# Graph kernel, second pass: the order of VectorE's three stacks and of the next group's small products

## What was changed

In a turn of the second pass, VectorE's wait for the rows of the next group stays where it was. Before, `uvec` and `tval` of the next group came behind the wait, then the first stack, then the two sums, then the second and third stack. Now the three stacks come behind the wait, and then `uvec`, `tval` and the two sums. No instruction is added or taken away.

```diff
-            def gathered2(g, r, k_):
-
-                eng.wait_ge(s_gat[1][r], 16 * TILE_G * k_)
+            def gathered2(g, r):
+
                 rv = rows[r][:, :].rearrange("p (t f) -> p t f", f=RT)
...
                 last.then_inc(s_red[1], 1)
                 if not last_group(g):
-                    gathered2(g + 1, (r + 1) % RING, k_ + (r + 1) // RING)
+                    eng.wait_ge(s_gat[1][(r + 1) % RING], 16 * TILE_G * (k_ + (r + 1) // RING))
                 if not first(g, 1):
-                    stack(1, g - 1, 1 - b, [0])
+                    stack(1, g - 1, 1 - b)
                 if not last_group(g):
+                    gathered2(g + 1, (r + 1) % RING)
                     gathered2_sums(g + 1, (r + 1) % RING)
-                if not first(g, 1):
-                    stack(1, g - 1, 1 - b, [1, 2])
-            gathered2(0, 0, 1)
+            eng.wait_ge(s_gat[1][0], 16 * TILE_G)
+            gathered2(0, 0)
             gathered2_sums(0, 0)
```

## What the kernel has to compute

```python
rhat = edge_vec / (jnp.linalg.norm(edge_vec, axis=-1, keepdims=True) + 1e-12)
sh1 = rhat * float(np.sqrt(3.0))
...
w = _edge_weights(edge_attr, fc1_w1, fc1_b1, fc1_w2, fc1_b2)
wa = w[:, :NS * NS].reshape(E, NS, NS)
wb = w[:, NS * NS:].reshape(E, NV, NS)
s = s0[dst]
v = v0[dst]
path_a = jnp.einsum('ei,eij->ej', s, wa)
path_b = jnp.einsum('eic,ec,eij->ej', v, sh1, wb) * float(1.0 / np.sqrt(3.0))
msg = (path_a + path_b) * float(1.0 / np.sqrt(NS + NV))
node1 = _seg_mean(msg, src, N)
return _bn_scalar(node1, bn1_gs, bn1_bs)
```

## Where the time went without the edit

| what | value |
| --- | --- |
| time, median of 3 runs | 4136.02 us (4133.83 to 4138.2) |
| the profiled execution's own time | 4139.28 us |
| its span | 4137.2 us |
| VectorE (DVE) busy | 3692.2 us, 89% of the span |
| TensorE (PE) matmul busy | 3723.5 us, 90% |
| ScalarE (ACT) busy | 3154.2 us, 76% |
| GpSimd (POOL) busy | 2949.2 us, 71% |
| chain that ended last, by engine | POOL 39%, PE 32%, issue 15%, DVE 10%, DMA 3% |

### One profiled run, no edit

How to read it: one execution, slowest core, us unless ns; L and a number is a source line. 1 busy time by engine, 2 the same in 40 slices (tenths; PEclk the granted TensorE clock), 3 DMA queues, 4 the chain that set the end, 5 groups by cost and what they waited for, 6 DMA issues and landing times.

```text
span 4137.2 us, 87821 instructions
## 1 busy us (share of the span) xinstructions
PE 3723.5 (90%) x22594; PEld 2275.4 (55%) x22594; DVE 3692.2 (89%) x10412; ACT 3154.2 (76%) x7709; POOL 2949.2 (71%) x2900
## 2 busy tenths in 40 slices
PE   7999999999997777777767789999999989999997
PEld 5777777777774333333333345555555545555554
DVE  8999999999998999999999877787778778888887
ACT  7999999999996898888888745455455557777776
POOL 6666666666663777777777567777777757777776
PEclk9999999999998889999999899999999999999999
DMA  3222222222221112111111111111111111111111
GB/s 70 46 45 45 46 44 45 46 45 45 45 44 38 37 41 41 39 41 40 41 40 40 33 50 19 19 19 17 19 19 19 16 37 27 25 26 26 25 25 16
DMA packets 219731, 144.96 MB, mean 35 GB/s; under 512 B 71049, under 2 KB 218927, under 8 KB 219537
## 3 DMA queue, kind: packets, MB, share of 16 engines
q0 software_dynamic: 92544, 37.95, 9.8%
q1 hardware_dynamic: 94688, 79.34, 7.0%
q10 hardware_dynamic: 32432, 26.95, 2.2%
HBM read 111.87 MB, written 32.12 MB: 35 GB/s over the span
## 4 chain that ended last, share of the span: by engine, by line
POOL 39%; PE 32%; issue 15%; DVE 10%; DMA 3%; ACT 1%; DVEq 0%; SPq 0%; ACTq 0%; POOLq 0%
POOL rows L419 28%; PE PS L477 20%; POOL rows L461 10%; PE PS L504 6%; DMA rows<-y_d,cidx_i 2%; PE PS L493 2%; PE PS L482 2%; DVE ysb L1445 1%; PE PS L641 1%; DVE prod L1403 1%; DVE prod L1178 1%; DVE ysb L1455 1%; DVE stk L1162 1%; DVE msg L1320 1%; DVE hids L1531 0%
## 5 line engine op out<-in xcount | busy, mean ns | idle before, releaser
L477 PE MATMUL PS<-low,stk 128*116 128x392 bf16 (+1 forms) x7272 | 1421.6, 345 | 271.8 <-DVE stk L1162 271.5
L477 PEld LDWEIGHTS PS<-low,stk 128*116 128x116 bf16 (+1 forms) x7272 | 819.9, 124 | 730.8 <-DVE stk L1162 373.9
L419 POOL DMA_INDIRECT rows<-in_x,ysb x808 | 847.3, 1049 | 407.5 <-DVE prod L1178 219.2
L419 POOL DMA_INDIRECT rows<-row_d,ysb x808 | 794.9, 984 | 299.5 <-issue 245.0
L419 POOL DMA_INDIRECT rows<-y_d,cidx_i x708 | 716.1, 1011 | 261.3 <-issue 209.1
L461 POOL DMA_INDIRECT rows<-y_d,cidx_i x568 | 587.9, 1035 | 200.8 <-issue 171.5
L1178 DVE TENSOR_TENSOR prod<-PS,rows 128x640 f32<-128x640 f32 x808 | 627.5, 819 | 23.5 <-PE PS L504 4.2
L1162 DVE TENSOR_TENSOR stk<-high,part 128x464 bf16<-128x464 bf16 (+1 forms) x1212 | 463.0, 410 | 0.2
L787 ACT ACTIVATE ldist<-k,s_lo 128x392 bf16<-128x392 f16 x808 | 436.1, 610 | 8.7 <-DVE ysb L1091 1.3
L641 PE MATMUL PS<-low,stk 128*128 128x392 bf16 x2448 | 421.4, 330 | 16.7 <-DVE stk L1455 16.5
L641 PE MATMUL PS<-ysb 128*128 128x392 bf16 x2400 | 412.1, 330 | 6.9 <-DVE ysb L1455 6.9
(11 more groups left out here) (234 smaller groups left out, 6715.4 us busy)
## 6 DMA issues: line engine op xcount, KB each, us to landing
hid_d<-hids ACTq DMA_DIRECT2D x404, 64.0 KB
hids<-hid_d SPq DMA_DIRECT2D x202, 128.0 KB
attr<-in_attr SPq DMA_DIRECT2D x202, 112.0 KB
rows<-y_d,cidx_i POOLq DMA_INDIRECT x1276, 2.4
rows<-in_x,ysb POOLq DMA_INDIRECT x808
rows<-row_d,ysb POOLq DMA_INDIRECT x808
hi_r<-srow_d SPq DMA_DIRECT2D x85, 128.0 KB, 3.2
key_r<-srow_d SPq DMA_DIRECT2D x60, 112.0 KB, 2.8
```

The costliest lines, as they stand in the source:

```text
L419: eng.indirect_dma_start(rows[r][:, u * (width + room) + room:(u + 1) * (width + room)], None, table, bass.IndirectOffsetOnAxis(idx[:, g * ...
L477: last = mm(PS[0:cols, ACC + half, 0:LO8], stk[b][:, part_, u * cols:(u + 1) * cols], low[b][:, u, half * LO8:(half + 1) * LO8], start=Fal ...
```

## Measured

New time over old: 0.9977, so close to no change.

| | before | after |
| --- | --- | --- |
| time, median | 4135.08 us | 4126.62 us |
| ratio, 95% interval | | 0.9977 (0.9969 to 0.9985) |
| span of the profiled execution | 4137.2 us | 4122.9 us |
| GpSimd busy in the second pass's gathers (808 issues) | 794.9 us | 784.8 us |
| start of the first gather issue of the second pass | 1311.82 us | 1311.51 us |

The kernel became 8.5 us faster. The table, its rows from the third on read from the two traces, says where: up to the 31st group the gathers gained 1.2 us (1.47 us, of which they had 0.31 us at their start), then they gained evenly, 9.0 us more by the pass's last issue.

A forecast was written before the change was run, and what follows sets the result against it. The prediction took GpSimd's gathers to set the turn at 5.10 us, with 0.35 us of VectorE slack. Its terms summed to 0, plus up to 2.5 us, with an unsigned issue-length term: 4135 us, range 4115 to 4152.

The forecast's parts named there:

- Gathers set the turn; stacks that are ready sooner buy nothing: Second pass: gathers set a 5.10 us turn; third stack ending about 0.45 us earlier helps only TensorE and ScalarE, buying nothing.
- The first stack no longer fills the gap between `uvec`, the first product on the landed rows, and its sum: VectorE between `uvec` and its sum: a stall of at most 0.1 us, inside the slack of 0.35 us a turn.
- The early turns, in which VectorE has extra work and no slack: Some 25 early turns, VectorE without slack: the stall there would cost at most 2.5 us.
- The issues' length may move, sign unknown: GpSimd's gather issues, mean 0.973 us: stacks shift against them, an unsigned term, from 4113 us to 4153 us.
- within 0.2%: Whole kernel: time within 0.2% of before, chance 0.54, against 0.26 faster and 0.20 slower.
- No stretched issue at all would save 23 us: Gather issues all at 0.94 us: some 175 turns save 4 x 0.033 us each, 23 us, giving 4113 us.
- The other way: stacks in one run stretch one issue in every turn: One gather issue a turn stretched to 1.17 us: mean 0.998 us, 0.10 us a turn more, 4153 us.

## Looking back

### Why the time came out inside the range, and which step of the prediction missed

The main cause, outright: in the second pass GpSimd's indirect gathers set the turn, and an issue that begins while VectorE runs an operation with two SBUF inputs is held up until about that operation's end. The new order puts fewer issue starts into the stacks, the three products that spread the message parts (0.42 us each): 79 of 633 between 1500 and 2300 us, against 157 of 626. The mean issue fell from 0.973 to 0.959 us, four issues a turn, some 175 turns: 9.8 us, beside a measured gain of 8.5 us (0.9977, 0.9969 to 0.9985). With the stacks replaced by an operation of the same length at the same place that reads one input from PSUM, the mean issue was 0.944 us in the old order and 0.946 us in the new one, and the two orders were equal (0.9946 and 0.9949 of the kernel before).

What the prediction said, point by point:

- *Gathers set the turn; stacks that are ready sooner buy nothing.* Right. With a plain copy in place of the gathers the old order took 4040.97 us and the new one 4089.5 us: the turn shortened by up to half a microsecond once the issues were gone, and without them the new order was the slower one. With the PSUM input, where the gathers still set the turn, the order made no difference.
- *The first stack no longer fills the gap between `uvec`, the first product on the landed rows, and its sum; the stall is at most 0.1 us and hides in VectorE's slack of 0.35 us a turn.* It hid, but the term was mis-sized. From the start of `uvec` to the start of `rest`, the subtraction that opens the next turn, stacks left out, VectorE took 0.46 us before and 0.54 us after in most turns, as estimated. Two costs were not seen. The small sums now stand at the end of the loop's body, which holds four groups: 0.32 us of idle in front of `rest` in one turn of four, 0.08 us a turn, where there was none while two stacks stood there. And the first products start 0.18 us behind the start of `rest` on average, up to 0.24 us, instead of 0.135 us. In all the new order costs VectorE about 0.25 us a turn, measured with the gathers replaced by a plain copy (4.61 against 4.86 us). VectorE's wait for rows shrank from 54.4 to 9.5 us in 800 us: little slack is left.
- *The early turns, in which VectorE has extra work and no slack, cost up to 2.5 us.* Not seen: the pass's first issue had come 0.3 us earlier than before, and the 31st group's first issue came 1.5 us earlier. GpSimd issued without a pause there too (1345 to 1450 us; no gap was over 0.35 us in either order), its mean issue 1.067 us before and 1.054 us after, so a cost of VectorE did not show in the time.
- *The issues' length may move, sign unknown, down to 4113 us or up to 4153 us.* This was the step that decided, and it missed by leaving the sign open and the term out of the sum: the sum was 0 plus up to 2.5 us, 4135 us was forecast, "within 0.2%" was the likeliest outcome, and 4126.62 us was measured, 0.23% faster (0.15 to 0.31%). That the time lies inside the range is owed to this term, which made the range wide to both sides, and not to the sum. The trace of before held the rule. Of its issues that began with 0.30 to 0.40 us left of the last two stacks' run, every one took over 1.1 us; at about 0.45 us left, nearly all took at most 0.96 us. The row of GpSimd gave the phase: the next issue mostly starts 1.0 to 1.2 us behind the landing of the rows, which fell inside the last two stacks (0.81 to 1.56 us behind it) in the old order, and would fall at the end of the moved run (0 to 1.1 us behind it). Laying the moved run over the issue starts would have pointed to the sign, though not to the size: in the new order VectorE seldom waits for the landing (9.5 us in 800), so the phase drifts, and one issue in every second turn still begins in a stack.
- *No stretched issue at all would save 23 us.* Right in size: with the PSUM input the old order saved 21.9 us.
- *The other way: stacks in one run stretch one issue in every turn, 4153 us.* Not seen: 34 issues over 1.05 us in some 158 turns, about one turn in five, against 67 before.

On this the Trainium skill, page "SBUF — State Buffer", section "SBUF: two separate sides", says that VectorE and GpSimd share one pair of SBUF ports as an exclusive lock, which a VectorE operation takes in a two-port mode, or with two SBUF inputs against a GpSimd operation that reads SBUF. The runs agree on the two inputs: 61 of 628 issues took over 1.05 us beside float32 stand-ins with two SBUF inputs, none of 641 beside stand-ins with one. On what the page says of the loser, that it is blocked for the whole instruction, only one direction agrees: an issue waits for about a stack's end, but 30 runs of three stacks that began at most 0.05 us behind the start of a 0.94 us issue took 1.11 us on average and 1.13 us at most, against 1.08 us with the gathers replaced by a plain copy. There the measurement decides.

Left open: which read at the start of an issue waits is not shown (the offsets in SBUF are a guess), nor why four issues of the old order that began just ahead of the third stack were held through it (1.43 us), while 27 others, which began as close ahead of it, were not held at all. What delays the first products behind `rest` was not isolated either.

### What to carry to other kernels

Where GpSimd's gather issues set the pace, lay VectorE's operations with two SBUF inputs over the issues' start times: the sum of work did not show this gain, the phase did, and the trace of before already holds the delay as a function of the phase. Reading one of the two inputs from PSUM took away nearly all of the delay here, in either order (mean issue 0.944 and 0.946 us). Small operations that wait for each other cost VectorE more at the end of the loop's body than in front of and between the stacks, so such an order needs slack to pay for it: the same order that gained 8.5 us here lost 48.5 us once VectorE set the turn.

### What was not expected of the hardware

- A float32 product over 256 elements (420 ns) holds up issues as the bf16 product over 512 does (421 ns): 61 and 67 issues over 1.05 us in the old order. The element type was not the cause.
- The delay is a saw over the phase, not a share of the overlap: 0.05 us of shift (0.40 to 0.45 us of the run of stacks left) was the difference between 1.21 and 0.94 us.
- The end of a loop's body cost VectorE 0.32 us in one turn of four when short operations that wait for each other stood there, and nothing visible when two long stacks did.
